# A two-layer batched kernel: adapter sums turned by VectorE, and another order at the end of the last batch

### Which function is being tuned?

```python
# layer 0
output = jnp.einsum('bsi,oi->bso', hidden_states, W) + b
sign = (2 * mask - 1).astype(hidden_states.dtype)
diff = jnp.einsum('bsi,bio->bso', hidden_states, sign)
return output + diff * coeff[:, None, None]
...
# layer 1
result = jnp.einsum('bsd,od->bso', x, base_weight) + base_bias
A = lora_A_w[adapter_ids]
Bw = lora_B_w[adapter_ids]
h = jnp.einsum('bsd,brd->bsr', x, A)
lora_out = jnp.einsum('bsr,bor->bso', h, Bw)
result = result + lora_out
...
# the whole
x = x + layer0(x, L0_cond_W, L0_cond_b, condB_coeff, mask_Bx4096x4096_ik1)
x = x + layer1(x, itok_B_6_15, ...)
```

### What was edited?

h is no longer copied by ScalarE and transposed by TensorE. VectorE reads it from PSUM and turns it by 32x32 blocks in four instructions, each for 32 partitions and both row halves, into `h_rows` in SBUF (rows 0 to 15 of it hold h), and ScalarE and VectorE split it from there. In the last batch one part of the stage before the last, (1, 2), is computed after the last stage's first two parts; the first four parts get their finishing matmul together, and the last two get theirs each right behind its own matmuls. The parts come in the order of `LAST`. Five stores take the place of six: parts 2 and 3, neighbours in columns, go in one store; part 4 is stored from ScalarE's queue, all others from SyncE's.

```diff
+    LAST = ((0, 0), (1, 0), (0, 1), (0, 2), (1, 1), (1, 2))
+    HELD = ((1, 2),)
+    def sum_at(b, t):
+        return LAST[t] if b == NB - 1 else divmod(t, 3)
...
+            def store_last(t):
+                st, j = LAST[t]
+                if t % 2 == 0 or t == 3:
+                    sp.wait_ge(z_moved_act, moves_before(NB - 1) + (1 if t == 0 else 2))
+                if t % 2 == 1:
+                    sp.wait_ge(z_moved_dve, moves_before(NB - 1) + t // 2 + 1)
+                cols = z_cut(NB - 1, j)[2]
+                if t == 3:
+                    other = z_cut(NB - 1, LAST[2][1])[2]
+                    cols = slice(min(cols.start, other.start), max(cols.stop, other.stop))
+                sp.dma_start(out[NB - 1, st * P:(st + 1) * P, cols], zst[:, st, cols]).then_inc(z_stored[st], 16)
...
-            for q in range(6):
-                store_z(NB - 1, q)
+            for t in (0, 1, 3, 5):
+                store_last(t)
             for st in range(ST):
-                sp.wait_ge(z_stored[st], 16 * stores_before(NB))
+                sp.wait_ge(z_stored[st], 16 * (stores_before(NB) - (1 - st)))
...
-            def move_h(b):
-                act.wait_ge(h_done, b + 1)
-                if b >= 2:
-                    act.wait_ge(h_turned, b - 1)
-                cut = z_cut(b, 0)[3]
-                nc.scalar.activation(h_row[:, :, :], ps[:, ZB[0][0]:ZB[1][0] + 1, cut],
-                                     ACT.Copy).then_inc(h_moved, 1)
-
             def h_parts_hi(b):
                 act.wait_ge(h_turned, b)
                 act.wait_ge(h_cleared, 1)
                 act.wait_ge(z_done, sums_before(b))
-                nc.scalar.activation(ht[0:R, :], ps[0:R, l1_bank(KT * b + 9), 0:S], ACT.Copy).then_inc(h_hi, 1)
+                nc.scalar.activation(ht[0:R, :], h_rows[0:R, :, :].rearrange("r t m -> r (t m)"), ACT.Copy).then_inc(h_hi, 1)
                 act.wait_ge(h_hi, h_hi_before(b) + 1)
...
-            move_h(NB - 1)
             h_parts_hi(NB - 1)
-            for q in (0, 2, 4):
-                move_z(NB - 1, q)
+            for t in (0, 2, 4):
+                move_z(NB - 1, t)
+            cols = z_cut(NB - 1, LAST[4][1])[2]
+            act.wait_ge(z_moved_act, moves_before(NB))
+            act.dma_start(out[NB - 1, P:2 * P, cols], zst[:, 1, cols]).then_inc(z_stored[1], 16)
...
+            def turn_h(b):
+                dve.wait_ge(h_done, b + 1)
+                if b >= 2:
+                    dve.wait_ge(h_hi, h_hi_before(b))
+                first = z_cut(b, 0)[3].start
+                for a in range(P // Q):
+                    op = nc.vector.transpose(h_rows[:, :, a * Q:(a + 1) * Q],
+                                             ps[a * Q:(a + 1) * Q, ZB[0][0]:ZB[1][0] + 1, first:first + Q])
+                op.then_inc(h_turned, 1)
             def h_parts_lo(b):
                 dve.wait_ge(h_hi, h_hi_before(b) + 1)
-                nc.vector.tensor_tensor(ht[32:32 + R, :], ps[0:R, l1_bank(KT * b + 9), 0:S], ht[0:R, :].bitcast(F32),
+                nc.vector.tensor_tensor(ht[32:32 + R, :], h_rows[0:R, :, :].rearrange("r t m -> r (t m)"), ht[0:R, :].bitcast(F32),
                                         ALU.subtract).then_inc(h_lo, 1)
...
                 if c == 0 and b >= 2:
+                    turn_h(b - 1)
                     h_parts_lo(b - 1)
...
+            turn_h(NB - 1)
             h_parts_lo(NB - 1)
...
-            def turn_h(b):
-                pe.wait_ge(h_moved, b)
-                for st in range(ST):
-                    op = nc.tensor.transpose(ps[0:R, l1_bank(KT * b + 9), st * P:(st + 1) * P], h_row[:, st, :], ident[:, :])
-                op.then_inc(h_turned, 1)
...
-            for n in range(KT + 1, NS + 1):
+            for n in range(KT + 1, NS):
                 b, c = divmod(n, KT)
                 m = n - 1
                 if c == 0:
-                    if n < NS:
-                        layer1(n, range(0, 4))
+                    layer1(n, range(0, 4))
                     pe.wait_ge(y_lo, m + 1)
                     layer2(m, 0, 0)
                     layer2(m, 1, 0)
-                    if n < NS:
-                        layer1(n, range(4, 8))
-                        turn_h(b - 1)
+                    layer1(n, range(4, 8))
                     layer2(m, 0, 1)
                     layer2(m, 1, 1)
-                    if n == NS:
-                        turn_h(b - 1)
                     layer2(m, 0, 2)
                     layer2(m, 1, 2)
                     for st in range(ST):
@@ -910,9 +928,20 @@
                     pe.wait_ge(y_lo, m + 1)
                     for st in range(ST):
                         for j in range(3):
-                            layer2(m, st, j)
-
-
+                            if n < NS - 1 or (st, j) not in HELD:
+                                layer2(m, st, j)
+            pe.wait_ge(y_lo, NS)
+            layer2(NS - 1, 0, 0)
+            layer2(NS - 1, 1, 0)
+            for st, j in HELD:
+                layer2(NS - 2, st, j)
+            layer2(NS - 1, 0, 1)
+            layer2(NS - 1, 0, 2)
+            for t in range(4):
+                finish(NB - 1, *LAST[t])
+            for t in (4, 5):
+                layer2(NS - 1, *LAST[t])
+                finish(NB - 1, *LAST[t])
```

More of the change, by code:

```diff
@@ L127, in two_layer_kernel @@
         w1raw = nc.alloc_sbuf_tensor_at("w1raw", [P, W1S, KT, P], F32, offset=zst_at)
+        abraw_at = nc.sbuf_base
         abraw = sb("abraw", [P, D])
+        h_rows = nc.alloc_sbuf_tensor_at("h_rows", [Q, ST, P], F32, offset=abraw_at)
         bt = sb("bt", [P, D], F32R)
@@ L131, in two_layer_kernel @@
         at = sb("at", [P, KT, 2 * P], F32R)
-        h_row = sb("h_row", [P, ST, R])
         bhl_at = nc.sbuf_base
@@ L192, in two_layer_kernel @@
         h_cleared = sem("h_cleared")
-        h_moved = sem("h_moved")
         h_turned = sem("h_turned")
@@ L482, in first_move_z, with move_z @@
                 nc.scalar.activation(zst[:, st, 0:HALF], ps[:, Z0 + 2 * st, :], ACT.Copy).then_inc(z_moved_act, 1)
-            def move_z(b, q):
-                st, j = divmod(q, 3)
-                act.wait_ge(z_done, sums_before(b) + q + 1)
+            def move_z(b, t):
+                st, j = sum_at(b, t)
+                act.wait_ge(z_done, sums_before(b) + t + 1)
                 act.wait_ge(z_stored[st], 16 * stores_before(b))
@@ L531, in _ @@
                 if c == 0 and b >= 2:
-                    move_h(b - 1)
                     h_parts_hi(b - 1)
@@ L622, in first_move_z, with move_z @@
                 nc.vector.tensor_copy(zst[:, st, HALF:], ps[:, Z0 + 2 * st + 1, :]).then_inc(z_moved_dve, 1)
-            def move_z(b, q):
-                st, j = divmod(q, 3)
-                dve.wait_ge(z_done, sums_before(b) + q + 1)
+            def move_z(b, t):
+                st, j = sum_at(b, t)
+                dve.wait_ge(z_done, sums_before(b) + t + 1)
                 dve.wait_ge(z_stored[st], 16 * stores_before(b))
```

### What did one profiled run look like?

The page is one execution under the profiler, slowest core; times in us unless marked ns, Lnnn a source line. Parts: engine busy times, 40 slices in busy tenths (PEclk is TensorE's granted clock), DMA queues, the critical chain, the costliest instruction groups (busy, mean ns, idle before and its releaser), DMA issues.

```text
span 409.3 us, 6109 instructions
## 1 busy us (share of the span) xinstructions
PE 396.6 (97%) x2358; PEld 364.1 (89%) x2358; DVE 283.1 (69%) x343; ACT 183.8 (45%) x294; POOL 27.4 (7%) x42
## 2 busy tenths in 40 slices
PE   4899999999999999999999999999999999999995
PEld 3787788899999999999999999999999999999994
DVE  1667978867876688577886679575986679575622
ACT  3565675543444344344444345353444334353322
POOL 2224121000001000010001000010001000000000
PEclk9999999999999999999999999999999999999999
DMA  8999986259531893159531893249731793246002
GB/s 282 267 284 270 272 220 172 73 151 254 150 102 57 200 246 98 58 141 246 166 103 56 200 217 110 75 129 216 200 98 49 197 232 107 88 130 168 0 2 103
DMA packets 93633, 63.33 MB, mean 155 GB/s; under 512 B 3612, under 2 KB 90916, under 8 KB 93605
## 3 DMA queue, kind: packets, MB, share of 16 engines
q1 hardware_dynamic: 93586, 62.95, 58.3%
q10 hardware_dynamic: 18, 0.00, 0.0%
HBM read 51.39 MB, written 8.39 MB: 146 GB/s over the span
## 4 chain that ended last, share of the span: by engine, by line
PE 95%; DMA 2%; SPq 1%; DVE 1%; issue 0%; POOL 0%; ACT 0%; DVEq 0%
PE ps L756 29%; PE ps L758 15%; PE ps L802 13%; PE ps L801 13%; PE ps L800 13%; PE ps L734 4%; DMA w0raw<-in_L_cond_W_dram 2%; PE ps L780 2%; PE ps L778 2%; PE ps L779 2%; PE ps L829 2%; PE ps L766 1%; PE ps L811 0%; DVE wm L589 0%; POOL w0raw L341 0%
## 5 line engine op out<-in xcount | busy, mean ns | idle before, releaser
L756 PE MATMUL ps<-xhl,whi 128*128 128x512 f32 x512 | 184.8, 399 | 0.0
L758 PE MATMUL ps<-xhl,wlo 128*128 128x256 f32 x512 | 143.4, 280 | 0.0
L756 PEld LDWEIGHTS ps<-xhl,whi 128*128 128x128 f32 x512 | 96.5, 188 | 20.0 <-DVE xhl L579 0.4
L800 PE MATMUL ps<-w1hi,yhl 128*128 128x344 f32 (+1 forms) x336 | 108.1, 322 | 0.0
L802 PE MATMUL ps<-w1hi,yhl 128*128 128x344 f32 (+1 forms) x336 | 107.7, 321 | 0.0
L801 PE MATMUL ps<-w1lo,yhl 128*128 128x344 f32 (+1 forms) x336 | 107.6, 320 | 0.0
L596 DVE SCALAR_TENSOR_TENSOR wlo<-wm,cs_minus,whi 128x1024 fp32r<-128x1024 f32 x64 | 81.6, 1274 | 25.3 <-ACT whi L421 25.2
L758 PEld LDWEIGHTS ps<-xhl,wlo 128*128 128x128 f32 x512 | 97.0, 189 | 0.3
L421 ACT ACTIVATE whi<-wm,cs_minus 128x1024 fp32r<-128x1024 f32 x64 | 73.7, 1152 | 43.0 <-DVE wm L589 42.9
L589 DVE SCALAR_TENSOR_TENSOR wm<-wm,cs_twice,w0t 128x1024 f32<-128x1024 int32 x64 | 83.8, 1310 | 10.3 <-ACT w0t L402 8.4
L447 ACT ACTIVATE ysum<-ps,b0col 128x256 f32<-128x256 f32 x64 | 30.3, 474 | 85.5 <-PE ps L758 85.3
(11 more groups left out here) (68 smaller groups left out, 217.3 us busy)
## 6 DMA issues: line engine op xcount, KB each, us to landing
wm<-in_mask_Bx4096x_ik_dram SPq DMA_DIRECT2D x64, 512.0 KB, 4.4
xraw<-in_x_dram SPq DMA_DIRECT2D x28, 256.0 KB, 5.8
w0raw<-in_L_cond_W_dram SPq DMA_DIRECT2D x8, 512.0 KB, 7.2
w1raw<-_L_cond_base_weight_dram SPq DMA_DIRECT2D x8, 512.0 KB, 7.4
out_dram<-zst SPq DMA_DIRECT2D x20, 172.0 KB, 2.1
bt<-bhl SPq DMA_DIRECT2D x48, 64.0 KB, 2.3
out_dram<-zst SPq DMA_DIRECT2D x8, 176.0 KB, 2.2
out_dram<-zst SPq DMA_DIRECT2D x8, 164.0 KB, 2.2
```

The lines of the kernel that those rows point to most:

```text
L756: nc.tensor.matmul(ps[:, bank, :], whi[:, s, k, :], xhl[:, b % 2, k, :], start=(k == 0), stop=False, skip_group_check=True)
L758: op = nc.tensor.matmul(ps[:, bank, 0:S], wlo[:, s, k, :], xhl[:, b % 2, k, 0:S], start=False, stop=(k == KT - 1), skip_group_check=True)
L800: nc.tensor.matmul(dst, hi, w1hi[:, c, cols], start=(c == 0), stop=False, skip_group_check=True)
```

### How fast was the old version?

| what | value |
|---|---|
| median of 3 runs | 410.96 us (410.69 to 412.39) |
| profiled execution | 411.09 us |
| its span | 409.3 us |
| PE busy | 396.6 us, 97% |
| DVE busy | 283.1 us, 69% |
| ACT busy | 183.8 us, 45% |
| PE's share of the chain that ended last | 95% |
| granted TensorE clock | digit 9 (90% or more) in all 40 slices |
| L566, VectorE's transposes of x, 128x1024 | 14 times, mean 2220 ns |
| L802, one of a part's three matmuls | 336 times, mean 321 ns |

### What was predicted before the run?

The prediction took TensorE to bound the kernel, with a tail of copies and stores behind it. From 411.0 us it took 1.3 us for batches 1 to 6 and 1.2 us for the tail: 408.5 us, range 407.5 to 410.0.

### Faster or slower?

New time over old: 0.9962, so close to no change.

The changed kernel took 410.49 us (median of 20 runs, 408.83 to 412.99) against 412.29 us for the kernel before, now also of 20 runs (410.69 to 416.54). The medians differ by 1.8 us. The ratio, estimated over all runs, is 0.9962 with a 95% interval of 0.9946 to 0.9978: 1.6 us less, or between 0.9 and 2.2 us. The 410.96 us from which the forecast started was the median of three of those 20 runs of before; the median of all 20 lies 1.33 us higher.

A forecast was written before the change was run, and what follows sets the result against it.

The forecast's parts named there:

- the starting level: Whole kernel before the change: 411.0 us, the time from which the forecast subtracts its two gains.
- the gain of the tail: End of the last batch: first stores start 0.9 us earlier, the end comes at 407.5 to 408.5, about 1.2 us gained.
- The middle, forecast 1.3 us less: Ends of batches 1 to 6: two TensorE transposes of 0.22 us leave the chain of waits, 1.3 us less.
- VectorE's four transposes would stay off the path: Batches 1 to 6: turning takes VectorE 0.8 us while TensorE still has 1.9 us of work before needing `ht`.
- The way to a slower end: Six batches: VectorE's wait and transposes delay layer 0's next weights, TensorE waits 0.4 us each, 412.1 us; slower 0.04.
- The tail is set by its stores' data: Program end: 1.05 MB fill the DMA engines about 3 us; earlier stores end it sooner, though the last matmul does not.
- The chances: Whole kernel's time: faster by over 0.5% 0.62, within 0.5% 0.34, slower 0.04.

### Why the prediction missed its range, and what in it was right

The main cause of the measured gain: at the end of each of batches 1 to 6, two TensorE transposes of the adapter's sums (h) stood on a chain that TensorE held without a gap, and they are gone. With the turning moved to VectorE and nothing else changed, the stretch from stage 8 to stage 63 (the middle of the program) fell from 318.39 to 317.14 us, the same to a hundredth as in the changed kernel; with TensorE's turning kept it stayed at 318.39 in four profiles of five (318.70 in the fifth). That is 6 times 0.21 us. The second, smaller gain is the tail, from ScalarE's copy of layer 0's sum in the last stage to the end of the program: 11.65 to 11.00 us. Together 1.9 us, inside the 0.9 to 2.2 us that the timing gives.

The forecast was 408.5 us, at most 410.0, and 410.49 was measured. Two terms of its sum were mis-sized: the starting level by 1.3 us, which is the larger miss, and the gain of the tail by 0.55 us. Point by point:

- **The starting level, taken as 411.0 us: the first step that failed.** It stood on the median of three runs, 410.96 us, whose highest was 412.39. Twenty runs gave 412.29, and two later sets 412.35 and 411.99. That is 1.29 us of the 2.0 us between forecast and measurement. It says nothing against the mechanism: three runs happened to come out low, and the range had room for 1.5 us above its forecast, not for the two misses together. From 412.29 us the traces' 1.25 + 0.65 us give 410.4, against 410.49 measured.
- **The middle, forecast 1.3 us less: right.** It measured 1.25 us. Also right was that VectorE's four transposes would stay off the path: `ht`, the split h that the finishing matmuls read, stood 1.3 us before TensorE needed it at the end of batch 6. TensorE had 3.2 us of work there between the start of the turning and its first finishing matmul, and turning and splitting took 1.9 us. The way to a slower end, in which VectorE's wait for h delays the next weights, did not occur: the middle fell by the whole price of the transposes.
- **The tail, forecast 1.2 us less: mechanism right, size wrong; the second step that failed.** It measured 0.65 us. The forecast let `ht` stand at 402.6 us, TensorE run dry at 402.2 and wait 0.4 us, and the first store start 0.9 us earlier. `ht` stood at 402.94, TensorE ran dry at 402.42 and waited 0.62 us, and the first store came 0.49 us earlier. The four transposes took 1.01 us, not 0.8, and began 0.08 us later than forecast (this execution reached the last stage 0.06 us later); ScalarE's first copy took 0.42 us instead of 0.37, now that it reads SBUF; some 0.05 us more went into hand-overs, and another 0.10 us lies between `ht` and the first finishing matmul. The last finishing matmul ended at 405.19 us, not near 404.7. The 1.2 us was also more than the forecast's own steps give: if the data start 0.9 us earlier and take as long as before, the end comes 0.9 us earlier. The other 0.3 us was the middle of a stated end of 407.5 to 408.5 us, whose low end left out the 0.9 us that lay between the last data and the end of the span. With TensorE turning h in the same new order the first store came 0.4 us sooner still and the tail took 10.6 us. So the new order with its five stores is worth 1.05 us at the end, of which the stores are 0.1, and VectorE's turning gives 0.4 us of it back there, where nothing hides it.
- **The tail is set by its stores' data: right.** The last copy out of PSUM ended later than before (405.74 us, before 405.5) and the program still ended earlier, because 1.05 MB keep the DMA engines full for 3 us from the first data on. The end follows the first store, not the last matmul: from first issue to end it is 4.87 us with six stores in the kernel before, 4.87 with the turning alone, 4.89 with six stores in the new order and 4.77 with five, wherever the first issue falls; only one execution, with one issue of 1.24 us, took 5.37.
- **The chances.** The forecast favoured a gain of over 0.5% (0.62); the measured 0.38% is within 0.5%, and its interval of 0.22% to 0.54% reaches just past that line. The traces' sum of 1.9 us is 0.46% of this kernel.

On the transposes the Trainium skill, "VectorE: DVE Perf Modes", section "The three transpose paths", says that VectorE's transpose works on 32x32 blocks only and cannot span its banks. The kernel is written to that: four instructions, one for each 32 partitions, stand where TensorE has two. The same page's table of cycles (section "The TRN2 errata — SBUF-src ops pay a fixed extra latency per instruction") would give an estimate of (120 + 64) / 0.96 GHz = 192 ns for an operation of 64 elements from PSUM; the trace has 237 to 253 ns, and the measurement decides. Four of them would take 0.77 us by that estimate, where 1.01 us was measured, so it falls short by as much as the forecast's 0.8 us did.

On the stores the Trainium skill, "DMA: Bandwidth & Descriptors", section "Where 436 GB/s comes from", gives about 358 GB/s as one core's limit for transfers between HBM and SBUF. The trace comes near it but does not stop there: in the last 4.8 us of the changed kernel, in slices of 0.12 us, most slices with the DMA engines full show 328 to 405 GB/s, and the mean of all that are full is 368. With the engines that full, another way of issuing the same bytes can win little: five stores on two queues in place of six on one won 0.1 us.

### What carries over to other kernels?

Work taken from the engine that bounds the kernel is worth its full price only where the engine that takes it over has slack before the result is needed: the same four transposes were free in six batches and cost 0.4 us in the last. The two can be chosen apart; VectorE's turning in the middle with TensorE's in the last batch is estimated from these runs at 1.25 + 1.05 = 2.3 us, but was not run. At the end of a program whose last stores fill the DMA engines, aim at the first store and not at the last matmul. Before a forecast of half a per cent, time the starting kernel often enough: three runs put it 1.3 us too low, which is as much as the larger of the two gains. When a change is worth less than the scatter of the opening (here 2.8 us over eight profiles), compare traces between marks behind it: seven of eight middles agreed with their kind to 0.01 us, where timing gave an interval of 1.3 us. But take more than one trace: the eighth was 0.3 us off, and one tail was 0.6 us off.

### What did the runs show of the hardware that was not expected?

- Four VectorE transposes of 32x64 fp32 from PSUM take 1.01 us, 0.24 us each; one of 128x1024 from SBUF takes 2.23 us. An estimate from the two, which differ in source and partitions as well as in size, is (2228 - 243) / (1024 - 64) = 2.1 ns for each further element per partition.
- One issue of a store took 1.24 us instead of 0.33 to 0.46 us, once in the tails of eight profiles, and its data paused for some 0.6 us; that tail was 0.6 us longer than those of two other runs with the same order of work. A load of 16 KB of instructions began 0.45 us before that issue; that it was the cause is not shown. A single trace of a tail can mislead by as much as the effect that is looked for.
